# A graph layer with residual and LayerNorm on one core: where the second pass's first loads are issued, when the wide masks are made, where the weights are loaded, and which bank the last tile uses

**Profiler page.** The page is one execution under the profiler, slowest core; times in us unless marked ns, Lnnn a source line. Parts: engine busy times, 40 slices in busy tenths (PEclk is TensorE's granted clock), DMA queues, the critical chain, the costliest instruction groups (busy, mean ns, idle before and its releaser), DMA issues.

```text
span 1234.2 us, 25021 instructions
## 1 busy us (share of the span) xinstructions
PE 1180.4 (96%) x8552; PEld 1109.3 (90%) x8552; DVE 942.3 (76%) x1795; ACT 758.6 (61%) x1197; POOL 490.9 (40%) x252
## 2 busy tenths in 40 slices
PE   9999998999999999996999999999999999999985
PEld 9999998899898998995999999999998889999975
DVE  5666666754565645533899999999999999999995
ACT  2222222353453534543888888888888888888866
POOL 1000000055454545442233433433346776776761
PEclk9999998999999999998999999999999999999998
DMA  8999999798998989796466566565677787787863
GB/s 281 396 402 409 397 412 368 238 243 216 224 241 208 259 200 226 182 240 225 171 243 267 217 249 248 238 250 226 241 293 319 306 323 323 308 328 316 314 196 116
DMA packets 92194, 334.94 MB, mean 271 GB/s; under 512 B 9818, under 2 KB 36334, under 8 KB 63598
## 3 DMA queue, kind: packets, MB, share of 16 engines
q1 hardware_dynamic: 78058, 321.37, 69.3%
q0 software_dynamic: 14080, 12.82, 8.4%
HBM read 196.00 MB, written 138.15 MB: 271 GB/s over the span
## 4 chain that ended last, share of the span: by engine, by line
PE 84%; DVE 7%; issue 5%; DMA 2%; ACT 2%; SPq 1%; DVEq 0%; ACTq 0%; POOL 0%; POOLq 0%
PE acc L981 44%; PE acc L1038 20%; PE vT L934 12%; PE vT L959 5%; PE vT L953 2%; DVE v_lo L726 1%; DMA xin<-in_x_dram 1%; DVE v_lo L723 1%; DVE e_lo L754 1%; DVE cross L764 1%; DVE y L880 1%; ACT v_hi L629 1%; DVE stats L899 1%; DMA zin<-z_table 1%; ACT y L689 1%
## 5 line engine op out<-in xcount | busy, mean ns | idle before, releaser
L610 POOL TENSOR_TENSOR xin<-xin,bias 128x1024 f32<-128x1024 f32 (+1 forms) x98 | 234.3, 2404 | 333.5 <-DMA xin<-in_x_dram 333.5
L589 POOL DMA_INDIRECT z_table<-y,own_i x98 | 154.9, 1581 | 381.3 <-issue 277.5
L726 DVE TENSOR_TENSOR v_lo<-vT,v_hi 128x1024 fp32r<-128x1024 f32 (+2 forms) x123 | 149.5, 1216 | 174.0 <-ACT v_hi L629 173.1
L629 ACT CAST v_hi<-vT 128x1024 fp32r<-128x1024 f32 (+2 forms) x123 | 124.3, 1010 | 247.1 <-PE vT L934 162.5
L689 ACT ACTIVATE y<-y,minus_mean,rstd 128x256 f32<-128x256 f32 (+1 forms) x392 | 203.4, 601 | 7.4 <-DVE minus_mean L890 7.4
L677 ACT ACTIVATE h_hi<-acc,bias 128x512 fp32r<-128x512 f32 (+1 forms) x196 | 134.9, 688 | 106.4 <-PE acc L1038 101.0
L981 PE MATMUL acc<-hi_w,h_hi 128*128 128x256 f32 (+1 forms) x784 | 164.5, 291 | 1.4 <-DVE y L880 1.4
L981 PE MATMUL acc<-hi_w1x,v_hi 128*128 128x256 f32 (+1 forms) x784 | 164.4, 291 | 1.4 <-DVE v_lo L726 1.4
L981 PE MATMUL acc<-lo_w1x,v_hi 128*128 128x256 f32 (+1 forms) x784 | 158.7, 284 | 0.0
L981 PE MATMUL acc<-hi_w1x,v_lo 128*128 128x256 f32 (+1 forms) x784 | 158.3, 283 | 0.0
L981 PE MATMUL acc<-hi_w,h_lo 128*128 128x256 f32 (+1 forms) x784 | 156.8, 281 | 0.0
(11 more groups left out here) (81 smaller groups left out, 2249.9 us busy)
## 6 DMA issues: line engine op xcount, KB each, us to landing
xin<-in_x_dram SPq DMA_DIRECT2D x75, 1024.0 KB
out_dram<-y SPq DMA_DIRECT2D x48, 1024.0 KB, 3.8
zin<-z_table SPq DMA_DIRECT2D x47, 1024.0 KB, 4.8
z_table<-zout SPq DMA_DIRECT2D x28, 1024.0 KB, 10.1
z_table<-fresh SPq DMA_DIRECT2D x25, 896.0 KB, 11.7
xin<-in_x_dram SPq DMA_DIRECT2D x80, 256.0 KB
z_rest<-zout SPq DMA_DIRECT2D x80, 256.0 KB, 4.7
zout<-z_rest SPq DMA_DIRECT2D x20, 1024.0 KB, 6.7
```

What stands on the lines that cost most here:

```text
L589: nc.gpsimd.indirect_dma_start(out=table[:, :], in_=sums_of(n)[0:P, j, :], in_offset=None, out_offset=bass.IndirectOffsetOnAxis(ap=own_i[0 ...
L610: nc.gpsimd.tensor_tensor(xin[0:P, half, t, :, :], xin[0:P, half, t, :, :], bias3[0:P, :].unsqueeze(1).to_broadcast([P, SUB, D]), ALU.add) ...
L629: nc.scalar.copy(to, of).then_inc(high, 1)
L726: nc.vector.tensor_tensor(to, of, hi, ALU.subtract).then_inc(split, 1)
```

**Timings so far.**

| what | before |
|---|---|
| median of three runs | 1239.35 us |
| profiled execution, its span | 1236.03 us, 1234.2 us |
| TensorE products (PE) busy | 1180.4 us, 96% |
| VectorE (DVE) busy | 942.3 us, 76% |
| ScalarE (ACT) busy | 758.6 us, 61% |
| GpSimd (POOL) busy | 490.9 us, 40% |
| granted TensorE clock, mean | 0.985 of full speed |
| normalizing activations, L689 | 392, mean 601 ns |

**Computes.**

```python
aggr = segment_sum(edge_attr, dst, num_segments=50000)
h = relu(concat([x, aggr], -1) @ W1 + b1)     # W1: 512 x 256
h = relu(h @ W2 + b2)                         # W2: 256 x 256
h = h @ W3 + b3                               # W3: 256 x 256
out = layernorm(x + h)                        # over 256, eps 1e-5
```

**Modification.** GpSimd, after its last indirect addition has landed, issues the three loads of the first four table tiles itself; SyncE did this before. The four `cross` masks of a wide group are made 8, 7 and 3 units ahead of its merge instead of 3 and 2, and the merge takes the products with `same` first, for both halves, and then those with `cross`. The loads of `W2`, `W3` and two biases and of the first three edge groups, which stood at one unit, are spread over later ones, with the splits of `W2` and `W3` moved to near the end of pass one. The third product of the last tile goes into `acc[0]` and no longer waits for the residual addition of the tile before; half of its normalization moves to VectorE.

```diff
+        def z3_of(step):
+            return acc[0] if step.c == TILES - 1 else z3
...
-            def load_later():
-                load_weight("w1a", w1[D:2 * D, :])
-                load_weight("w2", w2)
-                load_weight("w3", w3)
...
-                for n in range(E_RING):
-                    load_group(n)
...
                 if u.c == A_LOOP[1]:
-                    load_later()
+                    load_weight("w1a", w1[D:2 * D, :])
+                    load_group(0)
+                if u.c == A_LOOP[1] + 2:
+                    load_group(1)
+                if u.c == A_LOOP[1] + 6:
+                    load_group(2)
+                if u.c == FIRST_GROUP + 8:
+                    load_weight("w2", w2)
+                    load_weight("w3", w3)
...
             sp.wait_ge(added, 16 * CHUNKS)
-            first_z = table[0:2 * STEP, :].rearrange("(p t j) d -> p t (j d)", t=2, j=SUB)
-            for t, semaphore in enumerate((z_loaded_first, z_loaded[0])):
-                sp.dma_start(zin[:, 0, t, :, :].rearrange("p j d -> p (j d)"), first_z[:, t]
-                             ).then_inc(semaphore, 16)
-            load_pair(zin, z_loaded, table, Step(0, 2), 0)
             sp.wait_ge(transposed, U1 + 2)
...
+            pool.wait_ge(added, 16 * CHUNKS)
+            first_z = table[0:2 * STEP, :].rearrange("(p t j) d -> p t (j d)", t=2, j=SUB)
+            for t in range(2):
+                nc.gpsimd.dma_start(zin[:, 0, t, :, :].rearrange("p j d -> p (j d)"), first_z[:, t]
+                                    ).then_inc(z_first_loaded[t], 16)
+            second = rows_of(table, Step(0, 2), 0)
+            nc.gpsimd.dma_start(pair_of(zin, 1, slice(0, LANES)), second
+                                ).then_inc(z_first_loaded[2], 16)
             pool.wait_ge(bias3_loaded, 16)
...
             def count_cross(n, subs):
 
+                dve.wait_ge(dst_row_loaded[n % E_RING], 16 * (n // E_RING + 1))
...
+                    if ahead == 8 and wide(group):
+                        count_cross(group, range(0, 1))
+                    if ahead == 7 and wide(group):
+                        count_cross(group, range(1, 2))
                     if ahead == 3 and wide(group):
-                        count_cross(group, range(0, SUB // 2))
+                        count_cross(group, range(2, SUB))
                     if ahead == 2:
                         low_edges(group + 1)
-                        if wide(group):
-                            count_cross(group, range(SUB // 2, SUB))
...
+                    if step.c == TILES - 1:
+                        for j in range(SUB // 2):
+                            rows = y[0:P, step.c // 2 % 2, step.c % 2, j, :]
+                            nc.vector.tensor_scalar(
+                                rows, rows, mean_var[0:P, at, j, 0:1], rstd[0:P, at, j:j + 1],
+                                ALU.subtract, ALU.mult).then_inc(y_part_done, 1)
...
-                pe.wait_ge(e_split, n + (2 if wide(n) else 1))
+                pe.wait_ge(e_split, n + 1)
                 pe.wait_ge(same_done, subs_ahead(n + 1))
-                if wide(n):
-                    pe.wait_ge(cross_done, SUB * wide_ahead(n + 1))
...
-                            start=at == 0 and not wide(n), stop=at == len(passes) - 1)
+                            start=at == 0, stop=at == len(passes) - 1 and not wide(n))
+                if wide(n):
+                    pe.wait_ge(e_split, n + 2)
+                    pe.wait_ge(cross_done, SUB * wide_ahead(n + 1))
+                    for to, cols in halves:
+                        for j in range(SUB):
+                            for e in (e_hi, e_lo):
+                                last = nc.tensor.matmul(to, e[:, (n + 1) % 2, j, cols], cross[:, j, :],
+                                                        start=False, stop=j == SUB - 1 and e is e_lo)
...
-                    reached(pe, y_summed, step.count())
-                    rows_times(z3, lanes(step.c), SUB, h2_hi[:, step.slot(2)], h2_lo[:, step.slot(2)],
+                    if step.c < TILES - 1:
+                        reached(pe, y_summed, step.count())
+                    rows_times(z3_of(step), lanes(step.c), SUB, h2_hi[:, step.slot(2)], h2_lo[:, step.slot(2)],
```

More of the change, by code:

```diff
@@ L303, in bass_gnn_residual_norm @@
         fresh_set = sem("fresh_set")
-        z_loaded_first = sem("z_loaded_first")
+        z_first_loaded = [sem(f"z_first_loaded{n}") for n in range(3)]
         transposed, high, split = sem("transposed"), sem("high"), sem("split")
@@ L320, in bass_gnn_residual_norm @@
         std_done, rstd_done, shift_done = sem("std_done"), sem("rstd_done"), sem("shift_done")
-        y_done = sem("y_done")
+        y_done, y_part_done = sem("y_done"), sem("y_part_done")
         stored = [sem(f"stored{n}") for n in range(2)]
@@ L494, in phase1 @@
                 if u.c == A_LOOP[1]:
-                    load_later()
+                    load_weight("w1a", w1[D:2 * D, :])
[7 more added lines that the diff above has]
+                    load_weight("w3", w3)
+                    with nc.allow_non_contiguous_dma(reason="a bias of 256 words, once"):
+                        sp.dma_start(bias2[:, :], b2.rearrange("(k p) -> p k", p=LANES)).then_inc(
+                            bias2_loaded, 16)
+                    sp.dma_start(bias3[:, :], b3.unsqueeze(0).to_broadcast([LANES, D])).then_inc(
+                        bias3_loaded, 16)
                 for group in range(GROUPS + 1 - E_RING):
@@ L524, in phase2 @@
                     reached(sp, y_done, done.count(plus=2))
+                    if done.c == TILES - 2:
+                        sp.wait_ge(y_part_done, SUB // 2)
                     store_pair(out, y, stored, done, 0)
@@ L600, in phase2 @@
                     P, half, t = lanes(rest.c), rest.c // 2 % 2, rest.c % 2
-                    reached(pool, z_loaded[half], rest.turns(4, 16, 16 * parts_of(rest.c)))
+                    reached(pool, z_loaded[half], rest.turns(4, 16, 16 * parts_of(rest.c) - 16))
                     reached(pool, rest_loaded[half],
@@ L686, in phase2 @@
                     reached(act, shift_done, step.count(plus=1))
-                    for j in range(SUB):
+                    for j in range(SUB // 2 if step.c == TILES - 1 else 0, SUB):
                         rows = y[0:P, step.c // 2 % 2, step.c % 2, j, :]
@@ L839, in phase1 @@
                     know_rows()
-                if A_LOOP[1] + 5 <= u.c < A_LOOP[1] + 8:
-                    n = u.c - A_LOOP[1] - 4
-                    split_weight(n, ("w1a", "w2", "w3")[n - 1])
+                if u.c == A_LOOP[1] + 5:
+                    split_weight(1, "w1a")
+                if u.c == U1 - 5:
+                    split_weight(2, "w2")
+                    split_weight(3, "w3")
                 if u.c == FIRST_GROUP - 4:
@@ L879, in phase2 @@
                     rows = y[0:P, half, step.c % 2, :, :]
-                    nc.vector.tensor_tensor(rows, z3[0:P, :, :],
+                    nc.vector.tensor_tensor(rows, z3_of(step)[0:P, :, :],
                                             xin[0:P, x_half(step, True), step.c % 2, :, :],
@@ L941, in merge @@
                 P, J = group_shape(n)
-                pe.wait_ge(e_split, n + (2 if wide(n) else 1))
+                pe.wait_ge(e_split, n + 1)
                 pe.wait_ge(same_done, subs_ahead(n + 1))
-                if wide(n):
-                    pe.wait_ge(cross_done, SUB * wide_ahead(n + 1))
                 reached(pe, split, v.count(plus=-1))
[L947 to L954, removed]
+                halves = [(vT[v.slot(2)][:, k, :], slice(k * LANES, (k + 1) * LANES)) for k in range(KD)]
+                for to, cols in halves:
                     passes = [(e[0:P, n % 2, j, cols], j)
@@ L992, in phase1 @@
                     if u.c == FIRST_GROUP:
-                        pe.wait_ge(weights_split, len(raw))
+                        pe.wait_ge(weights_split, 2)
                     reached(pe, split, u.count(plus=1))
@@ L1013, in rows_of_z1 @@
                 half = step.c // 2 % 2
-                if step.c == 0:
-                    pe.wait_ge(z_loaded_first, 16)
+                if step.c < 4:
+                    pe.wait_ge(z_first_loaded[min(step.c, 2)], 16)
                 else:
-                    reached(pe, z_loaded[half], step.turns(4, 16, 16 * parts_of(step.c)))
+                    reached(pe, z_loaded[half], step.turns(4, 16, 16 * parts_of(step.c) - 16))
                 if step.c >= KEPT:
@@ L1026, in phase2 @@
                 if s.c == 0:
+                    pe.wait_ge(weights_split, len(raw))
                     rows_out(pe, Step(0, U1 - 2))
```

**Estimate beforehand.** TensorE's products, busy for 96% of the span, were taken as the bound, so only TensorE's waits and the lower clock's cost after them could be won: 17 + 4 + 6 + 2 = 29 us, less 3; predicted 1212 us, range 1203 to 1225.

**Effect.** Run time went down by 2.7%.

The changed kernel takes 1202.05 us at the median (1198.47 to 1209.29) against 1237.6 us before: ratio 0.9726, 95% interval 0.9663 to 0.9789, or about 34 us of 1237.6. A second set of runs gave 1208.51 us and 0.9757 (0.9709 to 0.9804). The profiled execution took 1209.29 us with a span of 1207.5 us; its mean granted clock was 0.989. Busy times: TensorE 1171.9 us, VectorE 936.6, ScalarE 756.9, GpSimd 493.0.

The account below looks back on a forecast made before the run.

Parts of the forecast that it names:

- The masks, counted as 17 us: At the wide merges: six TensorE waits for VectorE's masks, 13.1 us, and slow products after half, 4.4 us, saved; about 17 us.
- The table load, counted as 6 us: At pass two's start: TensorE waits 8.9 us as SyncE reaches the load behind its stores; GpSimd, free sooner, saves 6 us.
- The loads spread, counted as 4 us: At the one unit's loads: fewer bytes before an `x` load for which TensorE waits 5.7 us; 4 us saved.
- The end, counted as 2 us: At the end: the 1.4 us residual-addition wait goes, two of four 601 ns normalizations run beside the others; about 2 us.
- New waits, counted as 3 us against: 3 us taken off for new short waits, since VectorE needs a group's destinations 8 units ahead, soon after their load's issue.
- six stalls of about 6 us: Were that load late at every wide merge, VectorE would block low parts TensorE needs; ending slower, at about 1246 us.

**Why the prediction came out near, and which of its steps failed.**

**The main cause.** The wide merges no longer hold TensorE. Six waits for masks, 13.1 us together, are gone, and so are the slow products behind some of them (3.56 us for eight instead of 2.08). Most of this the earlier masks do: in the trace after, the masks of each of the six wide merges were done 1.7 to 2.8 us before its first product. What the new order of the products still hides is the low part of the next group's edges, done 0.6 to 0.8 us after that product began; no run has one without the other. How much of this reaches the end depends on which engine issues the first table load. With only the masks and the product order put back the kernel took 1217.36 us, against 1208.51 us for the changed kernel beside it: 8.9 us (12 us by the ratios to the kernel before, 0.9854 and 0.9757). With the table load on SyncE in both, it is 1224.7 against 1203.72 us: 21 us, both by the times and by the ratios (0.9918 and 0.9747). The whole change gave 26 to 36 us by the medians of two sets of runs. The 1224.7 us were measured with only the spread loads and the new end left of the change: these two gave about 10 us (0.9918 of the kernel before, 0.9885 to 0.9952).

**The masks, counted as 17 us.** I counted the six waits and the slow products behind half of them as saved. For pass one the step was right: TensorE ended it at 533.0 instead of 557.5 us, 24.5 us sooner together with the `x` loads, and with only the masks and the product order put back at 551.4 us, 18.4 us later. But not all of it reached the end, since pass two must wait for GpSimd's last indirect addition. That landed near 544 us, 11 us behind TensorE, and the wait for the table grew from 8.9 to 15.4 us.

**The table load, counted as 6 us.** This is the step that failed. I added the gain of GpSimd's earlier issue to that of the masks, as if TensorE would reach the turn between the passes at the same time as before. The two cover the same stretch. With the load back on SyncE and the new masks kept, the kernel took 1203.72 us, no more than with GpSimd; with the old masks, 1224.7 us against 1217.36 with GpSimd, 7.3 us more, of which the two traces show 3.4 us at the turn. SyncE was late only because the stores of a later pass one stood ahead of the load: it issued the load at 552.95 us with the old masks and at 539.18 us with the new ones, as soon as the last addition had landed. With the additions of the last two groups left out, the table wait vanished and the kernel took 1194.38 us, 14.1 us less (10.7 us by the ratios): the additions set the start of pass two, which I had not counted among the things that bound it. The Trainium skill, page "DMA: Bandwidth & Descriptors", section "Rules for kernel authors", says that an accumulating DMA must wait for the semaphore of an earlier one on the same bytes. The trace shows that price here: after the additions of a group that is not wide GpSimd stands for 4 to 9 us until they have landed.

**The loads spread, counted as 4 us.** I counted most of the 5.7 us wait for `x` as saved. It fell to 2.4 us, and TensorE came to the first wide merge at 220.9 instead of 226.5 us (228.54 less its wait of 2.03), 5.6 us sooner. For pass one the term was on the low side: with the loads at one unit again TensorE ended it at 540.0 instead of 533.0 us, 7.0 us later. The kernel then took 1215.52 us, but in its trace pass two began no later than in the changed kernel, and the longer span came from an operation of VectorE that was held for 7.05 us in pass two. What the spread loads are worth at the end stays open.

**The end, counted as 2 us.** I counted the last tile's wait for the residual addition as gone and two of its normalizations as run beside the others. Right: the wait for the residual addition went from 1.4 to 0.3 us (now for `h_lo`), and from the end of the last product to the end of the span it is 10.5 instead of 11.5 us.

**New waits, counted as 3 us against.** I took this off because VectorE needs the destinations of a group earlier, and named six stalls of about 6 us as the way to a slower kernel. VectorE did wait for destinations, four times, 4.0 us together and 1.7 us at the longest, but in pass one TensorE waited just 0.8 us for a low part. The mechanism was there, its size was not.

**What was not counted.** In the profiled execution before, VectorE was held for 7.07 us near 1189 us, which cost TensorE 7.3 us; the profiled execution after has no such hold. So the total came out near partly because two errors offset each other. Up to the first product of pass two I had counted 17 + 4 + 6 - 3 = 24 us, and the two traces show 18.0 (566.3 to 548.4 us); from there to the end I had counted 2 us, and they show 8.7. The forecast of 1212 us (the terms alone give 1239.35 - 26 = 1213 us) stands against medians of 1202.05 and 1208.51 us, of which the first lies just below the range of 1203 to 1225 us. The 7.3 us held in the kernel before were read from one execution; how many of the others had such a hold is not known.

**What to carry to other kernels.**

Before two gains at one meeting point are added, list everything that must have arrived there and when: the later arrival takes up what the earlier one wins. A chain of transfers that wait for one another, such as the indirect additions here, does not show as a wait of the busiest engine until that engine has become faster; look at its last landing beside the engine's own end.

**What the hardware showed unexpectedly.**

An operation of VectorE on 128 x 4 values, one per tile of pass two, took 0.16 us at the least and 1.18 us at the median of the trace before, but 7.07 us once there and 7.05 us once with the loads at one unit again. Both times it started within 0.04 us of an operation of GpSimd (1189.06 against 1189.07 us, 1169.75 against 1169.71 us), and it ended only with GpSimd's third operation in a row. When, at the same place near the end, it started 0.04 to 0.5 us ahead of GpSimd's operation, as in the six other traces, it took at most 0.6 us. Elsewhere in pass two it was held too, but until the end of one operation only: 2.04 us from 1151.71 us in the trace after, where GpSimd's operation ran from 1151.34 to 1153.74 us. Why it missed two such ends in the two long cases, the traces do not show. The Trainium skill, page "SBUF — State Buffer", section "Who interferes with whom", says that a VectorE instruction with two inputs in SBUF contends with a GpSimd instruction that reads SBUF, and that the port pair the two engines share is an exclusive lock. This operation has two such inputs, and the trace agrees: it stood through whole operations of GpSimd, once for 2.04 us and twice for 7 us.

The wait at the turn between the passes also costs clock. In the trace after, TensorE had stood idle for 15.4 us, and the granted clock while the first 16 transposes of pass two ran (548.4 to 552.1 us) was 0.51, the lower of its two levels (1.2 and 2.4 GHz). They took 3.68 us, against 1.91 us at a granted clock of 1.00 where the last additions were left out and no wait came ahead of them. Before the change, after a wait of 8.9 us, they took 3.31 us, so most of the loss in these transposes was there already. From 559 to 563 us the granted clock fell again, to 0.59, which the trace before does not show behind the turn.

The same table load, issued by GpSimd, took 4.47 us in the trace after, with the last stores of pass one issued 9 us before it, and 8.81 us with the old masks put back, with the last stores still being issued.
